# Top-1 experts: one region of rows per expert, groups scattered while later ones are scored, tiles loaded by address

## The diff under test

Each expert gets a region of its own in sorted_x, 32 tiles long, with 39 tiles more behind the last (295 tiles, 19.3 MB). A token's row is the start of its expert's region plus a running count, carried from group to group, so a group's rows are known once that group has been chosen and counted. The scoring loop is unrolled, reads X directly, and interleaves turning, scoring, choosing, counting and placing. GpSimd scatters a group when its rows are written. When all groups are placed, VectorE works out the list of tiles: the expert of each, its place among the 295 tiles, and each token's row in the packed sorted_y. SyncE loads the 39 tiles one by one, each from a place that it reads into a register. The waits for tiles stay in batches, now 0, 1-2, 3-14, 15-26 and 27-38. The clearing of sorted_x moves to the start of the linear attention stage.

```diff
-CUTS0 = (0, 3, 15, 27, SORTED)
+CUTS0 = (0, 1, 3, 15, 27, SORTED)
+REGIONS = E0 * B + SORTED
...
+    # linear_attention, block.sync: clear_rows(sp), given by decoder as
+    lambda sp: sp.dma_start(sorted_x.rearrange("(n p) d -> p n d", p=P), X[:, B:B + 1, :].to_broadcast([P, REGIONS, D])).then_inc(cleared, 16)
...
         def _(sp):
-            sp.wait_ge(consts_ready, 1)
-            sp.dma_start(x_tiles, zeros[:].unsqueeze(1).to_broadcast([P, SORTED, D])).then_inc(cleared, 16)
+            sp.wait_ge(tiles_ready, 1)
             sp.wait_ge(scattered, 16 * B)
+            at = []
             for k in range(len(CUTS0) - 1):
-                lo, hi = CUTS0[k], CUTS0[k + 1]
-                sp.dma_start(x_in[:, lo:hi, :], x_tiles[:, lo:hi, :]).then_inc(x_loaded[k], 16)
+                for j in range(CUTS0[k], CUTS0[k + 1]):
+                    at.append(sp.value_load(tile_at[0:1, j:j + 1], min_val=0, max_val=REGIONS - 1))
+                    sp.dma_start(x_in[:, j:j + 1, :], x_tiles[:, bass.ds(at[j], 1), :]).then_inc(x_loaded[k], 16)
...
         def _(pool):
-            pool.memset(zeros[:], 0.0).then_inc(consts_ready, 1)
-            with pool.Fori(0, GROUPS // 2) as i:
-                for p in range(2):
-                    pool.wait_ge(xT_ready, i * 2 + (p + 1))
-                    pool.tensor_copy(xg[p][:], group(X, i * 2 + p)).then_inc(copy_ready, 1)
...
             pool.wait_ge(cleared, 16)
-            pool.wait_ge(place_ready, 2)
+            for g in range(GROUPS):
+                pool.wait_ge(place_ready, g + 1)
+                for b in range(g * GB, (g + 1) * GB):
+                    pool.indirect_dma_start(sorted_x, bass.IndirectOffsetOnAxis(ap=place[:, b:b + 1], axis=0), X[:, b, :], None).then_inc(scattered, 16)
...
+            # tensor: turn_x, score and count of one group each
+            turn_x(0)
+            for g in range(GROUPS + 1):
+                if g + 1 < GROUPS:
+                    turn_x(g + 1)
+                if g < GROUPS:
+                    score(g)
+                if g == 0:
+                    pe.wait_ge(consts_ready, 2)
+                if g:
+                    count(g - 1)
...
                 if j in CUTS0:
-                    pe.wait_ge(x_loaded[CUTS0.index(j)], 16)
+                    pe.wait_ge(x_loaded[CUTS0.index(j)], 16 * (CUTS0[CUTS0.index(j) + 1] - j))
...
+            # vector: choose(g) is the five steps of before on 4 sequences
+            def assign(g):
+                within, totals = [bank[4 + g % 2][:, k * E0 * GB:(k + 1) * E0 * GB] for k in range(2)]
+                dve.wait_ge(counts_ready, g + 1)
+                route.done(dve.tensor_tensor_scan(upto_seq[:].rearrange("p e b -> p (e b)"), carry_on[:].rearrange("p e b -> p (e b)"), totals, 0.0, ALU.mult, ALU.add))
+                route.wait()
+                route.done(dve.tensor_tensor(row_of[:], upto_seq[:], over_last(carry[:], GB), ALU.add))
+                route.wait()
+                route.done(dve.tensor_copy(carry[:], row_of[:, :, GB - 1]))
...
+                dve.tensor_copy(place[:, g * GB:(g + 1) * GB], place_f[:, g * GB:(g + 1) * GB]).then_inc(place_ready, 1)
...
+            for g in range(GROUPS + 1):
+                if g < GROUPS:
+                    choose(g)
+                if g:
+                    assign(g - 1)
...
+            dve.tensor_tensor(tile_at[:], tile_f[:], number[:], ALU.add).then_inc(tiles_ready, 1)
...
+            dve.tensor_tensor(y_row[:], place_f[:], away[:], ALU.subtract).then_inc(y_row_ready, 1)
```

More of the change, by code:

```diff
@@ L345, in weights_2, with linear_attention @@
     weight("L0_xattn.dense_b", [P, D], row(a["L0_xattn_dense_b"]))
-def linear_attention(nc, X, ctx, w, ident, eps, loaded, n_loads, sem_stack):
+def linear_attention(nc, X, ctx, w, ident, eps, loaded, n_loads, sem_stack, clear_rows):
     with ExitStack() as stack:
@@ L398, in num_bank, with _ @@
             return sum_bank[s // 2][:, (s % 2) * (D + HEADS0):(s % 2 + 1) * (D + HEADS0)]
+        @block.sync
+        def _(sp):
+            clear_rows(sp)
         @block.gpsimd
@@ L718, in weights_3, with top1_experts @@
     weight_over("L0_ffn.proj", proj, a["L0_ffn_expert_proj"].rearrange("e d h -> d e h"))
-def top1_experts(nc, X, w, ident, eps, loaded, n_loads, used, nx, nw, sem_stack):
+def top1_experts(nc, X, w, ident, eps, loaded, n_loads, used, nx, nw, sem_stack, sorted_x, cleared):
     with ExitStack() as stack:
@@ L726, in top1_experts @@
         turn_bank, hT_bank, nw_bank, dt_bank, y_bank = bank[0:2], bank[2:4], bank[4:6], bank[4], bank[6:8]
-        sorted_x = nc.dram_tensor("sorted_x", (SORTED * P, D), F32).ap()
         sorted_y = nc.dram_tensor("sorted_y", (SORTED * P, D), F32).ap()
@@ L731, in top1_experts @@
         order = m.sb("order", [P, E0])
-        upto, ones, zeros = m.sb("upto", [P, P]), m.sb("ones", [P, P]), m.sb("zeros", [P, D])
+        upto, ones = m.sb("upto", [P, P]), m.sb("ones", [P, P])
         steps_of_p = m.sb("steps_of_p", [P, B])
-        carry_on = m.sb("carry_on", [P, E0, B])
+        carry_on, carry, base = m.sb("carry_on", [P, E0, GB]), m.sb("carry", [P, E0]), m.sb("base", [P, E0])
+        counts, skipped = m.sb("counts", [P, E0]), m.sb("skipped", [P, E0])
         xg, xTg = m.sb2("xg", [P, GB, D]), m.sb2("xTg", [P, N])
-        logits, rank, chosen = m.sb("logits", [P, B, E0]), m.sb("rank", [P, B, E0]), m.sb("chosen", [P, B, E0])
-        best, first = m.sb("best", [P, B]), m.sb("first", [P, B])
-        upto_seq, row_of = m.sb("upto_seq", [P, E0, B]), m.sb("row_of", [P, E0, B])
+        logits, rank, chosen = m.sb2("logits", [P, GB, E0]), m.sb("rank", [P, GB, E0]), m.sb("chosen", [P, B, E0])
+        best, first = m.sb("best", [P, GB]), m.sb("first", [P, GB])
+        upto_seq, row_of = m.sb("upto_seq", [P, E0, GB]), m.sb("row_of", [P, E0, GB])
         limits, more = m.sb("limits", [P, B]), m.sb("more", [P, E0, B])
-        tiles, ends, starts = m.sb("tiles", [P, E0]), m.sb("ends", [P, E0]), m.sb("starts", [P, E0])
+        tiles, ends = m.sb("tiles", [P, E0]), m.sb("ends", [P, E0])
         number, before = m.sb("number", [P, SORTED]), m.sb("before", [P, SORTED, E0])
         expert_f, expert = m.sb("expert_f", [P, SORTED]), m.sb("expert", [P, SORTED], mybir.dt.int32)
-        place_f, place = m.sb("place_f", [P, B]), m.sb("place", [P, B], mybir.dt.uint32)
+        shifted, tile_f, tile_at = m.sb("shifted", [P, SORTED, E0]), m.sb("tile_f", [P, SORTED]), m.sb("tile_at", [P, SORTED], mybir.dt.int32)
+        place_f, place, y_row = m.sb("place_f", [P, B]), m.sb("place", [P, B], mybir.dt.uint32), m.sb("y_row", [P, B], mybir.dt.uint32)
+        offset, moved, away = m.sb("offset", [P, E0]), m.sb("moved", [P, B, E0]), m.sb("away", [P, B])
         x_in, y_out = m.sb("x_in", [P, SORTED, D]), m.sb("y_out", [P, SORTED, D])
@@ L750, in top1_experts @@
         consts_ready, w_turned, w_ready = m.sem("consts_ready"), m.sem("w_turned"), m.sem("w_ready")
-        copy_ready, turned, xT_ready, logits_ready, l_ready = m.sem("copy_ready"), m.sem("turned"), m.sem("xT_ready"), m.sem("logits_ready"), m.sem("l_ready")
-        chosen_ready, counts_ready, place_ready = m.sem("chosen_ready"), m.sem("counts_ready"), m.sem("place_ready")
-        cleared, scattered = m.sem("cleared"), m.sem("scattered")
+        turned, xT_ready, logits_ready, l_ready = m.sem("turned"), m.sem("xT_ready"), m.sem("logits_ready"), m.sem("l_ready")
+        chosen_ready, counts_ready, place_ready, tiles_ready, y_row_ready = m.sem("chosen_ready"), m.sem("counts_ready"), m.sem("place_ready"), m.sem("tiles_ready"), m.sem("y_row_ready")
+        scattered = m.sem("scattered")
         x_loaded, y_stored = [m.sem(f"x_loaded{k}") for k in range(len(CUTS0) - 1)], m.sem("y_stored")
@@ L788, in _ @@
                 pool.memset(order[:, e:e + 1], float(E0 - e))
+                pool.memset(carry[:, e:e + 1], float(e * B * T - 1))
+                pool.memset(base[:, e:e + 1], float(e * B * T - 1))
             pool.memset(upto[:], 1.0).then_inc(consts_ready, 1)
-            pool.wait_ge(consts_ready, 2)
+            pool.wait_ge(consts_ready, 1)
             pool.memset(carry_on[:, :, 0:1], 0.0)
@@ L793, in _ @@
                                pattern=[[1, P]], channel_multiplier=-1).then_inc(consts_ready, 1)
+            pool.wait_ge(cleared, 16)
+            for g in range(GROUPS):
+                pool.wait_ge(place_ready, g + 1)
+                for b in range(g * GB, (g + 1) * GB):
+                    pool.indirect_dma_start(sorted_x, bass.IndirectOffsetOnAxis(ap=place[:, b:b + 1], axis=0), X[:, b, :], None).then_inc(scattered, 16)
             for sem in used:
                 pool.sem_clear(sem)
-            pool.wait_ge(cleared, 16)
@@ L797, in _ @@
-            pool.wait_ge(place_ready, 2)
+            pool.wait_ge(y_stored, 16 * (len(CUTS0) - 1))
+            pool.wait_ge(y_row_ready, 1)
             for b in range(B):
[L799 to L802, removed]
```

(103 more changed lines are left out.)

## The program it belongs to

```python
def _L0_ffn_ref(x, router_w, expert_fc, expert_proj):      # E = 8, HD = 512
    logits = jnp.einsum('btd,ed->bte', x, router_w)
    probs = jax.nn.softmax(logits, axis=-1)
    expert_ids = jnp.argmax(probs, axis=-1)
    mask = jax.nn.one_hot(expert_ids, E, dtype=x.dtype)
    h = jnp.einsum('btd,edh->ebth', x, expert_fc)
    h = jnp.square(jax.nn.relu(h))
    out_e = jnp.einsum('ebth,edh->ebtd', h, expert_proj)
    return jnp.einsum('ebtd,bte->btd', out_e, mask)
...
x = _layernorm(x + _L0_attn_ref(...))      # gated recurrence
x = _layernorm(x + _L0_xattn_ref(...))     # linear attention
x = _layernorm(x + _L0_ffn_ref(...))       # top-1 experts
...
```

## Baseline

| What | Value |
|---|---|
| Time, median of 3 runs | 1521.77 us (1521.01 to 1521.89) |
| Time of the profiled execution | 1521.65 us |
| Its span in the trace | 1519.9 us |
| Busy share of the span: TensorE, VectorE, ScalarE, GpSimd | 79%, 60%, 56%, 45% |
| Top-1 stage, first instruction (the zeros' memset) | 343.13 us |
| Clearing sorted_x: size, time to landing | 2496.0 KB, 10.2 us |
| Loading tiles: first issue; loads of 768 KB, time to landing (median) | 418.54 us; 6.6 us |
| First and last tile turned on TensorE | 421.1 and 494.2 us |
| Gathers: first and last start | 504.4 and 543.8 us |
| Two small weight loads of SyncE one after the other: starts | 571.42 and 571.89 us |

### Profiler output for the unedited kernel

The page is one execution under the profiler, slowest core; times in us unless marked ns, Lnnn a source line. Parts: engine busy times, 40 slices in busy tenths (PEclk is TensorE's granted clock), DMA queues, the critical chain, the costliest instruction groups (busy, mean ns, idle before and its releaser), DMA issues. The chain is left out here.

```text
span 1519.9 us, 23360 instructions
## 1 busy us (share of the span) xinstructions
PE 1198.1 (79%) x7864; PEld 992.0 (65%) x7864; DVE 913.4 (60%) x1993; ACT 844.6 (56%) x1674; POOL 686.0 (45%) x615
## 2 busy tenths in 40 slices
PE   3444588757089257886899999999999799999997
PEld 1222478646089245665577877787787688888885
DVE  1566478862145446986255666666666387868665
ACT  4555476432067136885466666666665465555554
POOL 0000268632700520112355665665566457777765
PEclk9666699885589658998799999999999699999999
DMA  8600000002121231000000000000000043344431
GB/s 152 185 0 0 0 1 1 1 1 69 54 74 43 58 86 23 1 1 1 1 1 1 1 2 2 1 2 1 1 2 2 7 144 125 121 129 125 127 124 60
DMA packets 70482, 65.68 MB, mean 43 GB/s; under 512 B 16696, under 2 KB 49378, under 8 KB 70242
## 3 DMA queue, kind: packets, MB, share of 16 engines
q1 hardware_dynamic: 66114, 59.57, 13.7%
q0 software_dynamic: 2048, 4.20, 0.9%
q10 hardware_dynamic: 2208, 0.47, 0.2%
HBM read 54.38 MB, written 9.83 MB: 42 GB/s over the span
## 5 line engine op out<-in xcount | busy, mean ns | idle before, releaser
L1975 POOL TENSOR_TENSOR t_hidden_part<-t_hidden,t_hidden_part 128x512 fp32r<-128x512 f32 x136 | 175.8, 1294 | 93.2 <-ACT t_hidden_part L2025 92.6
L2045 ACT ACTIVATE t_act_gate<-t_bank 128x512 f32<-128x512 f32 x136 | 81.0, 595 | 100.2 <-PE t_bank L2095 100.1
L2282 DVE TENSOR_TENSOR t_bank<-t_act_gate,t_bank 128x512 f32<-128x512 f32 x128 | 88.9, 694 | 65.7 <-PE t_bank L2095 34.9
L2095 PE MATMUL t_bank<-t_xT_high,t_wT_high 128*128 128x512 f32 x272 | 108.5, 399 | 0.4
L2095 PE MATMUL t_bank<-t_xT_low,t_wT_high 128*128 128x512 f32 x272 | 106.9, 393 | 0.0
L2095 PE MATMUL t_bank<-t_xT_high,t_wT_low 128*128 128x512 f32 x272 | 106.6, 392 | 0.0
L2289 DVE TENSOR_TENSOR t_hidden<-t_bank,t_combine 128x512 f32<-128x512 f32 x128 | 88.3, 690 | 4.1
L578 PE MATMUL la_bank<-L_xattn_dense_w,la_spread 128*128 128x128 f32 x512 | 70.6, 305 | 24.7 <-DVE la_res L681 24.7
L2025 ACT ACTIVATE t_hidden_part<-t_hidden 128x512 fp32r<-128x512 f32 x136 | 84.9, 624 | 7.9 <-DVE t_hidden L2289 7.4
L1470 POOL TENSOR_TENSOR L_xattn_Wkv<-L_xattn_Wkv,sa_top 128x960 f32<-128x960 f32 x32 | 57.3, 1791 | 67.9 <-DVE sa_top L1739 67.9
L2095 PE MATMUL t_bank<-t_hidden_part,t_wT_high 128*128 128x512 f32 x272 | 86.3, 398 | 0.3 <-POOL t_hidden_part L1975 0.3
(11 more groups left out here) (397 smaller groups left out, 3442.4 us busy)
## 6 DMA issues: line engine op xcount, KB each, us to landing
t_combine<-weights_of SPq DMA_DIRECT2D x256, 128.0 KB, 2.9
sorted_x<-t_zeros SPq DMA_DIRECT2D x1, 2496.0 KB, 10.2
t_x_in<-sorted_x SPq DMA_DIRECT2D x3, 768.0 KB, 6.6
sorted_y<-t_y_out SPq DMA_DIRECT2D x3, 768.0 KB, 3.6
X<-in_x SPq DMA_DIRECT2D x4, 512.0 KB, 8.3
L_ffn_fc<-in_L_ffn_expert_fc SPq DMA_DIRECT2D x1, 2048.0 KB
L_ffn_proj<-in_L_ffn_expert_proj SPq DMA_DIRECT2D x1, 2048.0 KB
out<-X SPq DMA_DIRECT2D x8, 256.0 KB, 3.2
```

The lines of the kernel that those rows point to most:

```text
L1975: pool.tensor_tensor(parts[1][u % (LAG1 + 1)][:], hidden[u % 4][:], parts[0][u % (LAG1 + 1)][:], ALU.subtract).then_inc(hidden_ready, 1)
L2045: act.activation(act_gate[u % 2][:], gate_bank[u % 2][:], ACT.Silu).then_inc(act_ready, 1)
L2095: done = pe.matmul(dst[:], weights[k], moving[l], start=(first and n == 0), stop=(last and n == 2))
L2282: dve.tensor_tensor(dst[:], act_gate[u % 2][:], up_bank[u % 2][:], ALU.mult).then_inc(product_ready, 1)
```

## Forecast, written ahead of the run

The prediction took GpSimd's scatter alone to set routing's end. Scatters 23 us earlier, less 10 for tile loads, less 0.5 for the first register read, gave 12 us saved: 1509.5 us, range 1499 to 1517 us.

## Measured

Run time stayed within half a per cent, down by 0.36%.

The changed kernel takes 1516.09 us (median of nine executions, 1512.64 to 1518.37 us) against 1521.01 us before (median of nine as well): ratio 0.9964, 95% interval 0.9953 to 0.9975. That is 4.9 us less, where 12 us less was forecast.

| Event | Before | After | Difference |
|---|---|---|---|
| First scatter | 376.9 | 352.8 | -24.1 |
| First tile load issued | 418.5 | 395.5 | -23.0 |
| First gather | 504.4 | 493.6 | -10.8 |
| First matmul of the state space stage | 558.8 | 547.7 | -11.1 |
| First transpose of the attention stage after it | 719.1 | 713.6 | -5.5 |

The account below looks back on a forecast made before the run.

Parts of the forecast that it names:

- The first scatter: Routing: scatters begin once group 0 is placed, near 353.5 us, 23 us earlier.
- the scatters: GpSimd in routing: 5.06 us of scattering per group against roughly 3.5 us on VectorE, so never starved; end at 394 us.
- 0.5 us: Start of SyncE's tile loads: the first register read costs 0.5 us of the saving.
- A load with its register read: SyncE's 39 tile loads: register read 0.60 us and issue about 0.48 us, together 1.1 us each.
- Tile 3: Tile stage: waits for 15 loads, 16.5 us plus 2.4 us of landing, against 8.4 us before; 10 us lost.
- The tile stage: Tile loads: 10 us lost at tile 3; later batches keep ahead of tiles at 1.9 us.
- the sum: Whole kernel: 23 us less 10, less 0.5 for the first register read, gives 12 us saved, so 1509.5 us.
- The rival that was put at 1530 us: Tile stage: SyncE loads over 1.9 us set the pace; at 2.5 us, 31 lost against 23; slower by over 0.2%: 0.08.
- Clearing 19.3 MB ahead of time: Clearing sorted_x: some 79 us at the present rate, hidden behind linear attention.

## Looking back

### Why the prediction failed in its sum, and what held

What was right: the scatters of the tokens into the experts' regions bound the routing, and letting each group's scatters start when that group is placed brought the whole scatter forward. The first scatter was forecast at 353.5 us and started at 352.8 us; the scatters were forecast to end at 394 us and ended at 393.2 us. The first tile load came 23.0 us earlier, where the first scatter came 24.1 us earlier; the difference is 1.0 us more between the last scatter and the first load, for which the forecast had 0.5 us. With the scatters held back until all groups were placed, and nothing else altered, the kernel took 1534.7 us, slower than the 1521.9 us of the kernel before: the overlap is the whole of the gain, and the rest of the change costs time.

Right in kind and nearly in size: the loads of single tiles give part of it back. A load with its register read was forecast at 1.1 us and took 1.1 us. There was luck in that: the issue was put at 0.48 us and most loads' issues took 0.33 us, so what lies between two issues took more than the forecast's 0.60 us; no run took it apart. Tile 3, whose batch waits for 15 loads, was forecast to be turned 18.9 us after the first load and was turned at 17.6 us, against 8.4 us before. The tile stage was forecast to lose 10 us and lost 12.2 us (98.1 us from first load to first gather, 85.9 us before). About 9.2 us of it lie ahead of tile 3. Another 2.6 us lie between tile 3 and the last tile (69.9 us against 67.3 us), and the forecast did not have them: the wait cost more than its length. TensorE stood 8.62 us for tile 3, and when it went on its granted clock was 0.50 from 413.2 to 417.2 us, so that tile 5 was turned 6.6 us after tile 3; in the kernel before, at 1.00 from 427 us on, it was 4.0 us. With batches of 4, 7, 12 and 13 tiles in place of three of 12, and SyncE's loads as slow as before, tile 3 did not wait and the kernel took 1505.2 us: the batch made the wait, not the pace. (Some 4 us of that time's lead over the changed kernel are a shorter state space stage, of which more below.)

Where it failed: the sum took what the top-1 stage saves for what the kernel saves, and so put the stages behind it at no difference, without a reason. The top-1 stage's end did come 11.1 us earlier, close to the 12 us of the sum (its terms, 23 less 10 less 0.5, make 12.5). But the state space stage behind it, with the same 721 matmuls and the same work on VectorE and ScalarE, took 165.9 us where it had taken 160.3 us, and so 5.6 of the 11.1 us never reached the end. This is the main cause of the miss: 1516.1 us instead of 1509.5 us.

What made it longer is TensorE's granted clock, the share of full speed at which the chip lets it run. The rows show two levels, 0.50 (1.2 GHz) and 1.00 (2.4 GHz). In this stage there are three places at which the level came out differently from trace to trace: some 15 to 35 us after the start, when TensorE has stood for about 8 us and comes back to work; one of the groups in the middle, which have gaps of 1.0 and 1.4 us; and the last 40 us, where the last groups leave gaps of 1 to 3 us. Stretches of 5 us of the kernel after, in the last group (columns: stretch, its length, busy time and count of TensorE, of its weight loads, VectorE, ScalarE, GpSimd, then the granted clock, the DMA share and GB/s):

```profile
683.90:688.90 5.00, 5.00 (x28) 5.00 (x28) 4.93 (x7) 2.84 (x6) 1.01 (x1) 0.57 0.01 3
688.90:693.90 5.00, 4.61 (x20) 3.75 (x18) 4.50 (x13) 2.24 (x6) 0.00 (x0) 0.50 0.00 0
693.90:698.90 5.00, 3.75 (x16) 3.49 (x16) 1.12 (x6) 0.24 (x1) 1.69 (x4) 0.57 0.00 0
```

and of the kernel before, at the same place in the program:

```profile
695.00:700.00 5.00, 4.57 (x25) 4.26 (x25) 4.93 (x7) 3.57 (x8) 1.53 (x1) 0.66 0.00 0
700.00:705.00 5.00, 4.00 (x32) 3.49 (x31) 4.05 (x15) 1.72 (x4) 0.68 (x3) 1.00 0.00 0
```

Before, the level had fallen for a few microseconds and was back at 1.00 from 700 us; after, it fell during the matmuls that start at 683.4 us, and the three stretches up to 699 us stand at 0.50 to 0.57. The same 16 matmuls of the last group (ss_mix with ss_xt) take 2.02 us in the one trace and 3.75 us in the other. The Trainium skill, page "TensorE: Matmul & The Clock Gate", Part 1, says that the lower level is the default, that the engine's activity releases the higher one, and that the number of slow matmuls differs from run to run of one kernel. The rows agree: in the kernel after the level was 0.50 when TensorE came back from standing 8.38 us in this stage, and 1.00 from 578.9 us on, some 16 us later, after more work; and the executions of one kernel differ in their mean granted clock, as told below.

Which of the two levels a place gets does not go with the kernel. Five kernels with the same state space stage, their profiled executions; the stage is cut where its second and its seventh group of eight begin (times in us, granted clock in brackets):

| Kernel | Stage starts | Up to the second group | Five middle groups | From the seventh group on | Stage takes |
|---|---|---|---|---|---|
| Before | 558.8 | 40.4 (0.82) | 83.7 (0.98) | 36.1 (0.83) | 160.3 |
| Changed, batches altered | 540.5 | 41.9 (0.76) | 83.8 (0.98) | 36.3 (0.83) | 161.9 |
| Changed, scatters held | 569.4 | 42.3 (0.76) | 83.8 (0.98) | 36.0 (0.83) | 162.0 |
| Changed, 5 us of pause ahead | 552.6 | 40.7 (0.81) | 82.1 (1.00) | 41.1 (0.69) | 163.9 |
| Changed | 547.7 | 42.7 (0.76) | 82.1 (1.00) | 41.1 (0.69) | 165.9 |

The low start costs 1.5 to 2.3 us, a fall in the middle 1.7 us, and the low end 4.8 to 5.1 us. In these traces a fall in the middle went with the quick end and a steady middle with the low end, so the end's net cost is some 3.3 us; five kernels are too few to say that one brings the other. The changed kernel has the low start and the low end, and against the kernel before that makes 2.3 - 1.6 + 5.0 us, which is the 5.6 us but for rounding. A pause of 5 us in front of the stage cost only 2.0 us in the end (2.5 us between the traced executions); the stage was 2.0 us shorter, as its start got the higher level back. The nine executions of the changed kernel first timed spread as well: four with a mean granted clock of 0.876 took 1512.6 to 1513.8 us, five with 0.867 or 0.868 took 1516.1 to 1518.4 us. The kernel before does the same: of 14 executions, four at 0.866 to 0.868 took 1523.7 to 1527.5 us, ten at 0.870 to 0.873 took 1519.8 to 1523.9 us. So the longer stage is not a fixed cost of the change. That the moment at which the stage starts decides the level fits these figures, but is not shown: no run tried to hold the level up, and no trace of one of the shorter executions of the changed kernel was taken.

The rival that was put at 1530 us, SyncE's loads as the bound of all tiles at over 1.9 us each, did not come about at 1.1 us each. The 31 us in it do not come out of the rows: 39 loads at 2.5 us and a landing of 2.4 us end 99.9 us after the first, 24 us after the 75.7 us at which the last tile was turned before, and the last batch's other 11 tiles at 1.9 us would add another 21 us. Clearing 19.3 MB ahead of time was free, as forecast: it was put at 79 us (2496 KB in 10.2 us make it 77 us) and landed 68.3 us after its issue at 165.7 us, long before the first scatter, and the top-1 stage started at 341.8 us against 343.1 us.

### What to carry to other kernels

When a serial chain of transfers waits for a complete plan, give each piece a place that doesn't depend on the others and start the chain with the first piece: here it took 23 us off the first load. When one large transfer becomes many small ones, cut the waits anew by the pace of the issuer (1.1 us a load here), since a batch of 12 that was one transfer now takes the time of all issues up to its last one; and count the wait with the slow clock behind it (8.6 us of standing, then 2.6 us here). And a saving inside a stage is not yet a saving of the kernel: look at stages behind it in which TensorE works with gaps, and allow some microseconds either way for the clock that they will be granted (5.6 us here).

### What the hardware showed that was not expected

One and the same state space stage, with the same instructions, took between 160.3 and 165.9 us in five kernels, at a granted clock of 0.90 to 0.86, and the difference came in three places: about 2 us at its start, 1.7 us in the middle and 5 us at its end. The fall in the middle came where no gap of TensorE in that group was over 1.4 us: the level dropped, and six matmuls took 4.54 us in place of 2.84 us. Clearing 18,880 KB from one SBUF row repeated took 68.3 us while linear attention ran and moved its end by no visible amount: top-1 began between 341.6 and 343.3 us in the five traces with it, and at 343.1 us without.
